# Centre smoothing and a 1x1 convolution: images written out instead of looped over, and the first block of an image blended later

### Which function is being tuned?

```python
# x (16, 256, 128, 128) f32; 80 centroids of 256; fc_w (256, 256, 1, 1)
sim = einsum('bchw,nc->bnhw', l2_normalize(x, axis=1), l2_normalize(centroids, axis=1))
idx = argmax(sim, axis=1)
mask = one_hot(idx, 80, axis=1)
sum_x = einsum('bnhw,bchw->bnc', mask, x)
count = sum(mask, axis=(2, 3))[:, :, None]
cent = sum_x / maximum(count, 1.0)                  # class means of this image
delta = einsum('bnhw,bnc->bchw', mask, cent) - x
alpha = exp(-mean(square(delta), axis=1, keepdims=True))
y = x + alpha * delta
out = relu(einsum('bchw,oc->bohw', y, fc_w[:, :, 0, 0]) + fc_b)
```

### What does the change do?

All engines' schedules write all images out; b is then a constant everywhere and only the loop over groups is left. In step 2 of an image (first_of(b, j, u, 2)) VectorE no longer takes the first block's difference at the step's start: it stands behind the mask and y_lo, and the blend moves from ahead of the mask to the end of the step, behind the next block's maximum, the second block's difference, x_lo and the search. ScalarE weighs that block behind the two copies of x instead of ahead of them. In the tail TensorE turns the one-hot matrices behind the transposes of y instead of ahead of them.

```diff
@@ schedule
-            with eng.Fori(2, B - 1 if last_apart else B) as b:
-                image_steps(b)
+            if images_apart:
+                for b in range(2, B - 1 if last_apart else B):
+                    image_steps(b)
+            else:
+                with eng.Fori(2, B - 1 if last_apart else B) as b:
+                    image_steps(b)
...
@@ all five engines: sync, gpsimd, scalar, vector, tensor
-            schedule(sp, step, apart=2)
+            schedule(sp, step, apart=2, images_apart=True)
...
@@ scalar, step
-                if pairs(b, j, u):
+                if tail(b, j, u) and pairs(b, j, u):
                     weigh(b, j, u, BLEND)
...
                     nc.scalar.activation(x_hi[:, :, 0:C], xt_of(b, j, u), ACT.Copy).then_inc(s_hi, 1)
                     if not taken(b, j, u):
                         keep_index(b, j, u)
+                    if pairs(b, j, u):
+                        weigh(b, j, u, BLEND)
                     if live(b, j, u, DELTA) and not first_of(b, j, u, 1):
                         weigh(b, j, u, DELTA)
...
@@ vector
             def late(b, j, u):
 
-                return pairs(b, j, u) or tail(b, j, u) and not entry(b, j, u)
+                return tail(b, j, u) and not entry(b, j, u)
...
+            def blends(b, j, u):
+                slot = (u + 2) % U
+                dve.wait_ge(s_alpha, alpha_done(b, j, u, 0))
+                place = kept(blend_place(b, j, u))
+                for t in range(T):
+                    if t == T // 2 and tail(b, j, u) and pairs(b, j, u):
+                        dve.wait_ge(s_alpha, alpha_done(b, j, u, 1))
+                    if t == T // 2 and closes(b, j, u):
+                        counts(b, j, u)
+                    last = nc.vector.scalar_tensor_tensor(blend[:, slot, t], blend[:, slot, t], alpha[:, u % 2, t:t + 1],
+                                                          place[:, t], ALU.mult, ALU.add)
+                last.then_inc(s_y, 1)
...
@@ vector, step
-                if pairs(b, j, u):
-                    if picks(b, j, u):
-                        picked_differences(b, j, u)
-                    else:
-                        differences(b, j, u, BLEND, blend_place(b, j, u))
+                if picks(b, j, u):
+                    picked_differences(b, j, u)
+                elif tail(b, j, u) and pairs(b, j, u):
+                    differences(b, j, u, BLEND, blend_place(b, j, u))
...
-                if live(b, j, u, BLEND):
...
+                if live(b, j, u, BLEND) and not first_of(b, j, u, 2):
+                    blends(b, j, u)
                 if live(b, j, u, 0):
                     dve.wait_ge(s_found, done(i))
...
                 if live(b, j, u, CONV) and not late(b, j, u):
                     rests(b, j, u)
+
+                if first_of(b, j, u, 2) and live(b, j, u, BLEND):
+                    differences(b, j, u, BLEND, blend_place(b, j, u))
                 if takes(b, j, u):
                     maximum(i + 1, sim_ps, True)
...
                 if takes(b, j, u):
                     image_rests(i, xt_of(b, j, u))
                     search(i + 1, sim_ps)
+                if first_of(b, j, u, 2) and live(b, j, u, BLEND):
+                    blends(b, j, u)
...
@@ tensor, step
-                if turns(b, j, u):
-                    turn(j)
                 if live(b, j, u, CONV):
...
                         last.then_inc(s_yt, 1)
+                if turns(b, j, u):
+                    turn(j)
```

More of the change, by code:

```diff
@@ L164, in live, with schedule @@
             return b < B or lag >= BLOCKS
-        def schedule(eng, step, end_in_full=False, apart=1, last_apart=False):
+        def schedule(eng, step, end_in_full=False, apart=1, last_apart=False, images_apart=False):
             def group(b, j):
@@ L396, in step @@
                                                 ).then_inc(s_gather[u], 16)
-            schedule(pool, step, end_in_full=True)
+            schedule(pool, step, end_in_full=True, images_apart=True)
         @block.scalar
@@ L487, in step @@
                         keep_index(b, j, u)
+                    if pairs(b, j, u):
+                        weigh(b, j, u, BLEND)
                     if live(b, j, u, DELTA) and not first_of(b, j, u, 1):
                         weigh(b, j, u, DELTA)
-            schedule(act, step, apart=2)
+            schedule(act, step, apart=2, images_apart=True)
         @block.vector
@@ L636, in step @@
                     nc.vector.tensor_tensor(mask[:, 0], order[:, :, :], per_class(four), ALU.is_equal).then_inc(s_class, 1)
-            schedule(dve, step, last_apart=True)
+            schedule(dve, step, last_apart=True, images_apart=True)
         @block.tensor
@@ L792, in step @@
                                 last.then_inc(s_conv, 1)
-            schedule(pe, step, last_apart=True)
+            schedule(pe, step, last_apart=True, images_apart=True)
 _INS = ["x", "L0_conv_centroids", "L0_conv_fc_w", "L0_conv_fc_b"]
```

### Where does the old version spend its time?

One profiled execution on the slowest core, in us unless ns is written; L12 is line 12 of the kernel. 1 busy time (PEld: TensorE's weight loads), 2 busy tenths in 40 slices (PEclk: granted clock), 3 DMA queues, 4 the chain that ended last, 5 costly groups with the idle time before them and its releaser, 6 DMA issues.

```text
span 3768.0 us, 95569 instructions
## 1 busy us (share of the span) xinstructions
PE 3668.7 (97%) x26742; PEld 3334.4 (88%) x26742; DVE 3551.2 (94%) x9299; ACT 3143.3 (83%) x8258; POOL 2194.3 (58%) x2539
## 2 busy tenths in 40 slices
PE   9899999999999999999999999999999999999988
PEld 9899898989989899898998989989898998989966
DVE  7899999999999999999999999999999999999987
ACT  5688888888888888888888888888888888888888
POOL 0465665656666565665656666566565665656654
PEclk9999999999999999999999999999999999999999
DMA  5577776767767677676777767677676776767754
GB/s 149 159 221 216 220 226 209 225 208 223 229 213 223 212 224 227 208 224 210 220 221 216 230 212 225 210 225 218 215 220 212 225 230 205 228 208 233 219 173 163
DMA packets 376804, 803.90 MB, mean 213 GB/s; under 512 B 49201, under 2 KB 49793, under 8 KB 376705
## 3 DMA queue, kind: packets, MB, share of 16 engines
q1 hardware_dynamic: 279168, 537.28, 49.4%
q0 software_dynamic: 97536, 265.68, 19.8%
HBM read 533.02 MB, written 269.75 MB: 213 GB/s over the span
## 4 chain that ended last, share of the span: by engine, by line
PE 81%; issue 4%; DMA 3%; ACT 3%; DVE 2%; POOL 2%; ACTq 0%; DVEq 0%; POOLq 0%
PE conv_ps L784 22%; PE sim_bank L679 17%; PE sum_bank L656 11%; PE conv_ps L789 11%; PE yt_ps L725 10%; PE xt_ps L752 10%; DMA blend<-centre_table,rows 2%; ACT square L424 2%; POOL blend L394 2%; DMA centre_table<-centre 1%; DVE blend L529 1%; ACT y_hi L463 1%; DVE x_lo L545 1%; DVE blend L607 0%; ACT alpha L429 0%
## 5 line engine op out<-in xcount | busy, mean ns | idle before, releaser
L394 POOL DMA_INDIRECT blend<-centre_table,rows x1923 | 1935.4, 1006 | 621.3 <-issue 601.2
L679 PE MATMUL sim_bank<-class_t,stage 128*128 128x80 f32 x7792 | 1200.5, 256 | 0.5 <-DVE class_t L514 0.5
L679 PEld LDWEIGHTS sim_bank<-class_t,stage 128*128 128x128 f32 x7792 | 1184.3, 193 | 0.7 <-DVE class_t L514 0.7
L424 ACT ACTIVATE square<-blend 128x256 bf16<-128x256 f32 x2048 | 828.0, 405 | 404.8 <-DVE blend L529 403.6
L607 DVE SCALAR_TENSOR_TENSOR blend<-blend,alpha,image 128x256 f32<-128x256 f32 x2048 | 862.5, 481 | 61.9 <-ACT alpha L429 58.7
L784 PE MATMUL conv_ps<-y_hi,w_hi 128*128 128x512 f32 x2048 | 852.2, 416 | 28.5 <-ACT y_hi L463 28.5
L784 PE MATMUL conv_ps<-y_hi,w_lo 128*128 128x512 f32 x2048 | 809.7, 395 | 0.0
L449 ACT ACTIVATE result<-conv_ps,bias 128x512 f32<-128x512 f32 x1024 | 643.7, 680 | 102.5 <-issue 65.5
L554 DVE TENSOR_TENSOR y_lo<-yt_ps,y_hi 128x512 fp32r<-128x512 f32 x1024 | 657.0, 683 | 41.7 <-ACT y_hi L463 41.6
L656 PE MATMUL sum_bank<-x_hi,mask 128*80 128x258 f32 x2048 | 677.4, 334 | 2.1 <-DVE x_lo L545 1.8
L656 PE MATMUL sum_bank<-x_lo,mask 128*80 128x256 f32 x2048 | 655.0, 323 | 0.0
(11 more groups left out here) (81 smaller groups left out, 3688.0 us busy)
## 6 DMA issues: line engine op xcount, KB each, us to landing
out_dram<-result SPq DMA_DIRECT2D x512, 512.0 KB, 5.4
stage<-in_x_dram SPq DMA_DIRECT2D x496, 512.0 KB, 4.6
blend<-centre_table,rows POOLq DMA_INDIRECT x1923
blend<-in_x_dram SPq DMA_DIRECT2D x16, 512.0 KB, 3.7
blend<-centre_table,index POOLq DMA_INDIRECT x93
centre_table<-centre POOLq DMA_DIRECT2D x16, 80.0 KB, 2.7
blend<-in_L_conv_fc_w_dram SPq DMA_DIRECT2D x1, 256.0 KB, 4.1
blend<-in_L_conv_centroids_dram SPq DMA_DIRECT2D x1, 80.0 KB, 2.1
```

The lines of the kernel that those rows point to most:

```text
L394: pool.indirect_dma_start(blend[:, u, t, :], None, table, bass.IndirectOffsetOnAxis(place[:, t:t + 1], 0)).then_inc(s_gather[u], 16)
L424: nc.scalar.activation(square[:, t], blend[:, slot, t], ACT.Square, accum_out=distance[:, slot % 2, t:t + 1]).then_inc(s_dist, 1)
L679: return nc.tensor.matmul(tile[:, t, :], place[:, k, t * P:(t + 1) * P], class_t[:, k, :], start=(k == 0), stop=(k == KC - 1))
```

### How long did it take before?

| | |
|---|---|
| time, median of 3 runs | 3765.3 us (3763.18 to 3773.69) |
| the profiled execution | 3770.89 us, span 3768.0 us |
| TensorE matmul busy | 3668.7 us, 97% |
| VectorE busy | 3551.2 us, 94% |
| ScalarE busy | 3143.3 us, 83% |
| GpSimd busy | 2194.3 us, 58% |
| mean granted TensorE clock | 0.995 of full |
| means of an image, first to last of 16 | 130.3 to 3583.9 us |
| the window 843 to 850 us | TensorE busy 5.21 of 7.00 us, clock 0.76 |
| the window 857 to 864 us | TensorE busy 7.00 of 7.00 us, clock 1.00 |

### What was expected?

TensorE was taken as the bound, 97% busy at 7.0 us a step; 25 us lost over fifteen turns, less up to 5 us at the end, was summed to +21 us: 3786 us, range 3755 to 3815.

### Did it help?

The edit cost 1.1% of the run time.

The changed kernel takes 3810.6 us (median of 4 runs, 3803.96 to 3813.54) against 3769.5 us beside it (4 runs). The ratio is 1.0108, 95% interval 1.0084 to 1.0131: 41 us slower.

What follows compares the result with a forecast made beforehand.

Steps and rivals of the forecast that it cites:

- the blend's new place: Step 2 of an image: y transposes wait for the first block's blend behind the second gather, 3.6 us beyond x_lo's end.
- 2.7 us on ScalarE and 1.2 us on TensorE: Image turns: ScalarE's 2.68 us on nothing before its first eviction and TensorE's 1.18 us behind it are removed.
- the earlier means: Image turns: centre and gathers can start about 2.3 us earlier, leaving 1.3 us lost if all passes on.
- 1.7 us a turn in sum: Net loss taken for each image turn, fifteen times, 25 us.
- its worse branch: Image turns: with half of the 2.3 us earlier gather passed on, 2.5 us are lost at each turn.
- the slow stretch of TensorE's clock: After the stall at a turn: longer idle may lengthen the low-clock stretch, estimated at up to 1 us.
- 5 us back at the end of the last image: End of last image: turning moved behind the y transposes gives back up to 5 us of waiting for VectorE's masks.
- The way to the other side: Image turns: second gather lands 3 us behind its last issue, turn 0.6 us shorter, kernel about 3752 us; faster 0.18.

### Why was the prediction right on the side and low on the size?

The forecast was 21 us slower, the measured loss 41 us: the side and the mechanism were right, the size was half of what came, and 3810.6 us lies 4 us below the upper end of the stated range.

**The cause.** In step 2 of each image VectorE now blends the first block behind its wait for the second block's gathered rows, and TensorE, whose next step begins with the transposes of y, idles 6.9 us a turn instead of 4.1 us. Moving that one call ahead of the wait, with the rest of the change in place, took the kernel from 3810.6 to 3755.3 us, 0.5% under the kernel before. Writing the images out alone took 3763.8 us, so the code's length is not to blame; the new order alone, with the images looped, took 3831.7 us.

**Predicted: the blend's new place is the main cost, 3.6 us beyond the end of x_lo.** Right. Before, in the turn into image 4, TensorE resumed 2.4 us behind the gather's arrival, with y already transposed; after, 4.9 us behind it, with 1.0 us of y transposes (at full clock) still to do: 3.5 us.

**Predicted: 2.7 us on ScalarE and 1.2 us on TensorE go with the outer loop.** They did: 13 turns had them before (2.65 to 2.99 us on ScalarE), and no written-out one stood on nothing for more than 0.29 us. But the row that this was read from was misread. The eviction at 357.24 us of the kernel before, with 0.21 us of idling, was taken for straight code; it is the outer loop's first pass. ScalarE sets the loop's counter at 357.0 us and takes the loop's branch for the first time at 587.1 us (its instructions on the loop's line: count, ns, first and last start):

```profile
L181 ACTq MOVE  x1: 29/29/29, 357.0 to 357.0; - x1
L181 ACTq FUSED_REGOPS  x14: 68/68/68, 357.0 to 3356.6; - x14
L181 ACTq COMPARE_BRANCH  x14: 34/50/50, 587.1 to 3582.6; - x14
```

The wait of 2.69 us stands behind that first branch:

```profile
589.80 1.26 ACT L449 ACTIVATE result<-conv_ps,bias 128x512 f32<-128x512 f32 x2 [2.69 <-issue]
```

So ScalarE stood still behind each of the 13 jumps back, and neither where the loop is entered nor where it is left (branch at 3582.6 us, next eviction at 3582.75 us). The register work on that line (FUSED_REGOPS) isn't it, as it is done at the entry too. The Trainium skill, "Runtime: NRT & Kernel Launch", section "Instruction fetch mechanics", says that instructions are prefetched in sequence only and that a taken branch to a page outside the window stalls the engine. ScalarE's trace agrees, at 2.65 to 2.99 us a jump. VectorE, whose own outer loop jumps back in the same way, went on without idle time (at 816.27 us, for one), so not every such jump costs this, and that the stall is the fetch wasn't tried apart.

**Predicted: the earlier means pass on between all and half of 2.3 us; 1.7 us a turn in sum.** This is the term that was mis-sized: a turn grew by 3.2 us. Timed from the end of the class sums, in images 3 to 15 on average, the means came 2.5 us earlier (at 0.4 us instead of 2.9 us), but the second block's difference on VectorE only 1.2 us earlier (at 21.5 us instead of 22.75 us). So 1.2 us was passed on, about half, and 3.5 - 1.2 = 2.3 us remain. The forecast named 2.5 us as its worse branch and took less. The missing 1.3 us is the table's write: in images 3 to 15 it is now issued 0.3 us behind a 512 KB output store and 0.7 us behind a 512 KB load (1.1 us, and 3.1 to 3.5 us, before), and takes 5.0 us to GpSimd's next copy instead of 2.3 to 3.4 us. With that store held back until the table had landed the write was back at 3.3 us, the difference came at 20.3 us, so that all of the 2.5 us was passed on, and the kernel took 3794.6 us instead of 3810.6 us. The Trainium skill, "DMA: Bandwidth & Descriptors", section "Issuing engines are not separate DMA queues", says that transfers of sync, scalar and gpsimd run on the same 16 DMA engines and interleave; this run agrees, at 1.7 us for the 80 KB write.

**Predicted: longer idling lengthens the slow stretch of TensorE's clock, up to 1 us.** Right in kind; its size is known only roughly. What a turn is longer than 32 steps of 7.00 us (224.0 us) and TensorE's idling doesn't explain was 230.2 - 224.0 - 4.1 = 2.1 us before and 233.4 - 224.0 - 6.9 = 2.5 us after, so about 0.4 us of it is new. The granted clock puts it higher. Before, it fell to the lower level in 8 of the 14 turns into images 2 to 15, and TensorE worked 29 us at that level; after, it fell in all 14, and TensorE worked 64 us at it. At half the speed that makes (64 - 29) / 2 / 14 = 1.2 us more a turn, an estimate. With 0.4 to 1.2 us for the clock and the 2.3 us above, the two terms make 2.7 to 3.5 us; 3.2 us were measured. The forecast's 1.7 us lay between the 1.3 us and 2.5 us that it gave for the gather alone, so the clock had hardly entered it.

**Predicted: 5 us back at the end of the last image, from turning behind the transposes of y.** Right: 184.1 us from the last means to the end before, 179.2 us after. With the images only written out it is 184.4 us, and 179.1 us in the looped kernel with the new order, so it belongs to the order, not to straight code. TensorE's waits for VectorE's masks in the kernel before (us in total, times, longest) have no counterpart after:

```profile
PE sim_bank L705 <- DVE mask L636: 5.0, 7, 0.7
```

**The way to the other side** was a second gather that lands 3 us behind its last issue, instead of 5. In the turn into image 4 it did land 3.6 us behind it (issue over at 845.20, difference at 848.75), and 3.1 to 5.0 us behind it in images 3 to 15. But behind the slow table write that last issue ended only 0.9 us earlier than before on average, timed from the end of the class sums, and the blend behind it still cost its 3.5 us.

### What carries over to other kernels?

When work is moved behind a wait, look at who needs it next: an item that the busiest engine takes first in its next step has to be done before the wait, where it costs nothing. Ask of every transfer that a change brings forward what it will be issued beside; a small write on the critical path is slowed by a bulk store that could as well wait. Where a loop's removal frees an engine ahead of a chain through DRAM, count the gain at the chain's end, not at its start: here 2.5 us at the means were 1.2 us at the gather. And before a row is taken as an example of straight code, look where the engine sets the loop's counter.

### What did the runs show of the hardware?

- An 80 KB write to DRAM issued 0.3 us behind a 512 KB store, itself behind a 512 KB load, took 5.0 us to the next instruction that waited for it; with the store held back, 3.3 us. In the kernel before, image 2 had the same neighbours (store 0.25 us, load 0.9 us ahead) and 5.2 us.
- ScalarE stood 2.64 to 2.99 us on nothing behind each jump back of an outer loop, and 0.21 us where the loop was first entered; written out, the same place had at most 0.29 us, and the kernel was 8.5 us faster. VectorE showed no such wait at its own jumps back.
- TensorE idling 1.63 and then 1.18 us, with 1.1 us of transposes between, was followed by the low clock as well (eight transposes in 1.97 us), as one idle stretch of 2.71 us was in the kernel that was only written out (1.73 us). The same idling isn't always followed by it: behind 3.02 us at the turn into image 13 of the kernel before the granted clock stayed at full.
